# Gate rows and mixing of a decay-attention layer, chunk by chunk, inside the slots of the expert layer ahead of it

**Trace summary.** The page is one execution under the profiler, slowest core; times in us unless marked ns, Lnnn a source line. Parts: engine busy times, 40 slices in busy tenths (PEclk is TensorE's granted clock), DMA queues, the critical chain, the costliest instruction groups (busy, mean ns, idle before and its releaser), DMA issues.

```text
span 517.4 us, 7329 instructions
## 1 busy us (share of the span) xinstructions
PE 344.4 (67%) x2618; PEld 232.9 (45%) x2618; DVE 275.6 (53%) x746; ACT 180.0 (35%) x317; POOL 199.4 (39%) x208
## 2 busy tenths in 40 slices
PE   5899998989879998898984587650812273444300
PEld 4566656555556555554631254350702163434200
DVE  8465866587486866787861124658586020101204
ACT  1456555665656655443532322200100030000000
POOL 4953323333213424201007002334000777888770
PEclk9999999999999999999998555555556585666755
DMA  6860021112111122368512000000201223333337
GB/s 193 321 219 2 1 84 43 47 56 46 39 64 40 41 65 47 84 236 235 170 29 86 6 1 1 0 2 0 81 1 22 62 50 47 46 49 46 30 35 243
DMA packets 28448, 37.13 MB, mean 72 GB/s; under 512 B 7798, under 2 KB 17366, under 8 KB 28156
## 3 DMA queue, kind: packets, MB, share of 16 engines
q1 hardware_dynamic: 20544, 29.77, 19.0%
q0 software_dynamic: 6144, 4.72, 6.3%
q10 hardware_dynamic: 1728, 2.23, 1.3%
HBM read 29.74 MB, written 6.84 MB: 71 GB/s over the span
## 4 chain that ended last, share of the span: by engine, by line
PE 21%; POOL 14%; DVE 12%; issue 6%; DMA 5%; ACT 2%; SPq 0%; ACTq 0%; DVEq 0%; POOLq 0%
POOL sums L1397 8%; POOL slots L1387 5%; PE ps L1199 4%; PE ps L941 3%; PE ps L1224 2%; PE ps L913 1%; PE ps L914 1%; PE ps L1050 1%; PE ps L915 1%; DMA sums_in<-sums 1%; PE ps L1202 1%; PE ps L1587 1%; DMA slots<-slot_rows,slot_row 1%; DVE hT L561 1%; DMA slot_rows<-gsel 1%
## 5 line engine op out<-in xcount | busy, mean ns | idle before, releaser
L417 POOL TENSOR_TENSOR hT<-hact,hbuf 128x512 f32<-128x512 f32 x32 | 42.2, 1319 | 102.1 <-ACT hact L684 90.4
L691 ACT ACTIVATE up_a<-ps,b_sb 128x512 f32<-128x512 f32 x52 | 35.8, 688 | 85.5 <-PE ps L915 85.5
L941 PE MATMUL ps<-hT,wexp_sb 128*128 128x512 f32 x104 | 55.3, 613 | 8.8 <-DVE hT L561 5.4
L913 PE MATMUL ps<-xh,wh 128*128 128x512 f32 x104 | 50.9, 489 | 2.3 <-DVE zbuf L551 2.3
L551 DVE SCALAR_TENSOR_TENSOR zbuf<-ps,b_sb,up_a 128x512 f32<-128x512 f32 x52 | 38.8, 747 | 25.3 <-ACT up_a L691 25.1
L1387 POOL DMA_INDIRECT slots<-slot_rows,slot_row x32 | 31.0, 968 | 43.3 <-issue 43.3
L1499 DVE TENSOR_TENSOR zbuf<-hact,ps 96x512 f32<-96x512 f32 x8 | 5.5, 684 | 71.8 <-PE ps L1587 71.8
L914 PE MATMUL ps<-xl,wh 128*128 128x512 f32 x104 | 41.2, 396 | 0.0
L915 PE MATMUL ps<-xh,wl 128*128 128x512 f32 x104 | 41.0, 394 | 0.0
L1578 PE MATMUL ps<-ident_sb,slots 128*128 128x128 f32 x32 | 8.0, 398 | 46.8 <-DMA slots<-slot_rows,slot_row 46.8
L367 POOL TENSOR_TENSOR ln_rstd<-ln_var,minus_half 128x4 f32<-128x4 f32 x12 | 13.1, 1094 | 56.8 <-DVE ln_var L362 56.7
(11 more groups left out here) (206 smaller groups left out, 763.8 us busy)
## 6 DMA issues: line engine op xcount, KB each, us to landing
wexp_sb<-in_wexp SPq DMA_DIRECT2D x8, 640.0 KB, 7.1
spread<-rw_rows SPq DMA_DIRECT2D x16, 256.0 KB, 3.4
wexp_sb<-in_wexp SPq DMA_DIRECT2D x1, 2496.0 KB, 10.4
sums<-zeros SPq DMA_DIRECT2D x2, 1088.0 KB, 6.4
spread<-rw_rows SPq DMA_DIRECT2D x8, 224.0 KB, 3.1
wl_raw<-in_wexp SPq DMA_DIRECT2D x1, 1664.0 KB, 7.4
spread<-rw_rows SPq DMA_DIRECT2D x8, 192.0 KB, 4.2
spread<-rw_rows SPq DMA_DIRECT2D x8, 160.0 KB, 3.5
```

Source lines behind the costliest of these rows:

```text
L417: pool.tensor_tensor(hT[:, n % 2, :], hact[:, n % 2, :], hbuf[:, n % 2, :], ALU.mult).then_inc(h_ready, 1)
L691: act.activation(up_a[:, n % 2, :], ps[:, UP, :], ACT.Identity, bias=w["b1"][:, k:k + 1]).then_inc(up_ready, 1)
L913: pe.matmul(o, high, xh[:, cols], start=True, stop=False, skip_group_check=True)
L941: pe.matmul(ps[:, DOWN, :], w["wexp0"][:, k, 2 * P:3 * P], hT[:, n % 2, :], start=first, stop=final, skip_group_check=True).then_inc(h_use ...
```

**Timings so far.**

| | us |
|---|---|
| time, median of 3 runs | 523.41 (523.06 to 523.96) |
| the profiled execution, its own time | 520.15 |
| span of the profiled execution | 517.4 |
| TensorE busy in the span | 344.4 |
| VectorE busy in the span | 275.6 |
| GpSimd busy in the span | 199.4 |
| ScalarE busy in the span | 180.0 |
| mean granted TensorE clock, share of full speed | 0.801 |

**Task.**

```python
x = x + cross_attention(layernorm(x), ctx)
x = x + experts_8(layernorm(x))
x = x + decay_attention(layernorm(x), ctx, ctx)     # layer 3
x = x + experts_32(layernorm(x))

def decay_attention(q, k, v):
    xc = concat([q, k, v], -1)
    ig, fg = xc @ igate_kernel + igate_bias, xc @ fgate_kernel + fgate_bias   # the gate rows, 4 heads
    cs = cumsum(log_sigmoid(fg))
    log_D = where(causal, cs - cs.T, -inf) + ig.T
    m = max(log_D, -1)
    C = (q @ k.T / sqrt(32)) * exp(log_D - m)                                 # the mixing, per sequence and head
    h = (C / (max(abs(sum(C, -1)), exp(-m)) + 1e-6)) @ v
    return (h - mean(h)) * rsqrt(var(h) + 1e-5) * outnorm_scale               # per head
```

**Change tried.** The gate rows and the mixing of a chunk become pieces, one for each slot, that the engines do at the end of their slot. The gate rows of chunk c are spread over ten slots that begin at expert step 19 + 13c, and the mixing over eight slots that begin at step 35, 43, 58 and 66; expert tiles take steps 0 to 51, and the down products end at step 53. So rows of chunks 0 to 2 and the mixing of chunks 0 and 1 lie among the expert tiles, and the mixing of chunks 2 and 3 and the rows of chunk 3 behind them. The rows are moved for one chunk at a time, the keys' rows go by DMA straight to where TensorE reads them, the values come by DMA from the context in memory, the products of q and k read their inputs in place, and GpSimd scales and adds the result for chunks 0 to 2. VectorE goes on forming the product of tanh plus one and z from the same step as before. The old loop over the chunks and the old functions for the gate rows are gone. In the diff below, most of the removed code is left out.

```diff
-        LAST_SLOT = FIRST + STEPS + 4
+        MIX_FROM = (35, 43, 58, 66)
+        CONSTANTS_AT = STEPS + 3
+        LAST_SLOT = FIRST + MIX_FROM[CHUNKS - 1] + 8
...
+
+        def rows_at(n):
+
+            c, i = divmod(n - (HT + 4 + DOWN_LAG), HT)
+            return (c, i) if 0 <= c < CHUNKS and i < 10 else (None, None)
+
+        def mixed_at(n):
+
+            for c in reversed(range(CHUNKS)):
+                if n >= MIX_FROM[c]:
+                    return c, n - MIX_FROM[c]
+            return None, None
 
...
+        def chunk_rows(c):
+            return slice(c * SPC * NH, (c + 1) * SPC * NH)
+
         def fused_pool(pool):
+            def mix_root(c):
+                pool.wait_ge(hvar_ready, c + 1)
+                pool.tensor_tensor(hv[:, :], hv[:, :], minus_half[:, :], ALU.pow).then_inc(hrstd_ready, 1)
+
+            def mix_add(c):
+                pool.wait_ge(hrstd_ready, c + 1)
+                pool.tensor_tensor(hn, hn, hv[:, :].unsqueeze(2).to_broadcast([P, TPC * NH, DH]),
+                                   ALU.mult).then_inc(mix_step, 1)
+                pool.wait_ge(mix_step, 2 * c + 1)
+                pool.tensor_tensor(hd, hd, w["out_scale"][:, :].unsqueeze(1).to_broadcast([P, TPC, D]),
+                                   ALU.mult).then_inc(mix_step, 1)
+                pool.wait_ge(mix_step, 2 * c + 2)
+                xc = x[:, chunk_tiles(c), :]
+                pool.tensor_tensor(xc, xc, hd, ALU.add).then_inc(C.x_updated, 1)
+
             def add_bo(c):
                 pool.wait_ge(A.xn_ready, c + 1)
...
                 if t == 2:
                     ln_root(pool, C, c)
+                if n == CONSTANTS_AT:
+                    slot_constants(pool)
+                c, m = mixed_at(n)
+                if m == 6:
+                    mix_root(c)
+                    if c < CHUNKS - 1:
+                        mix_add(c)
 
...
+            def forget_rows(c):
+                R = chunk_rows(c)
+                dve.wait_ge(rows_in, 16 * 2 * (c + 1))
+                dve.scalar_tensor_tensor(t0[R, :], fg_r[R, :], -1.0, fg_r[R, :], ALU.mult,
+                                         ALU.min).then_inc(minus_abs_ready, 1)
+                st.step(dve.tensor_scalar(t1[R, :], fg_r[R, :], 0.0, None, ALU.min))
+
+            def running_rows(c):
+                R = chunk_rows(c)
+                dve.wait_ge(row_act, 2 * (c + 1))
+                st.step(dve.tensor_tensor(t1[R, :], t1[R, :], t0[R, :], ALU.subtract))
+                st.step(dve.tensor_tensor_scan(cum[R, :], ones_r[R, :], t1[R, :], 0.0, ALU.mult, ALU.add))
+                dve.tensor_tensor(g_r[R, :], ig_r[R, :], cum[R, :], ALU.subtract).then_inc(g_ready, 1)
+                dve.wait_ge(g_ready, c + 1)
+                st.step(dve.tensor_tensor_scan(m_r[R, :], g_r[R, :], g_r[R, :], -3e38, ALU.max, ALU.max))
+                dve.tensor_scalar(neg_m[R, :], m_r[R, :], -1.0, None, ALU.mult).then_inc(neg_m_ready, 1)
+                dve.tensor_tensor(t2[R, :], cum[R, :], m_r[R, :], ALU.add).then_inc(row_max_ready, 1)
+
+            def copy_floor(c):
+                dve.wait_ge(en_turned, c + 1)
+                src = ps[0:S, SHARED, 0:SPC * NH].rearrange("s (h p b) -> s p h b", h=NH, b=2)
+                for b2 in range(2):
+                    last = dve.tensor_copy(en_tok[S * b2:S * b2 + S, chunk_tiles(c), :], src[:, :, :, b2])
+                last.then_inc(en_copied, 1)
+
+            def combine(c):
+                dve.wait_ge(dmat_taken, c + 1)
+                dve.wait_ge(qk_ps, 2 * c + 2)
+                for h in range(NH):
+                    at = (h // 2) * TPC * S
+                    qk = ps[:, QK + h % 2, at:at + TPC * S].rearrange("p (j s) -> p j s", s=S)
+                    last = dve.scalar_tensor_tensor(decay[:, :, h, :], qk, float(1 / np.sqrt(np.float32(DH))),
+                                                    decay[:, :, h, :], ALU.mult, ALU.mult)
+                last.then_inc(cmat_ready, 1)
+
+            def divide_and_centre(c):
+                W = DH + 1
+                dve.wait_ge(h_ps, c + 1)
+                o = ps[:, LOGD:LOGD + 2, 0:2 * NH * W].rearrange("p a (n d) -> p a n d", d=W)
+                na = n_a[:, :, :].rearrange("p (a j) h -> p a (j h)", a=2)
+                st.step(dve.tensor_copy(na, o[:, :, :, DH]))
+                st.step(dve.scalar_tensor_tensor(n_b[:, :, :], n_a[:, :, :], -1.0, n_a[:, :, :], ALU.mult, ALU.max))
+                if c == 0:
+                    dve.wait_ge(en_copied, 1)
+                st.step(dve.tensor_tensor(n_a[:, :, :], n_b[:, :, :], en_tok[:, chunk_tiles(c), :], ALU.max))
+                st.step(dve.tensor_scalar(n_b[:, :, :], n_a[:, :, :], MLSTM_EPS, None, ALU.add))
+                st.step(dve.reciprocal(n_a[:, :, :], n_b[:, :, :]))
+                dve.wait_ge(C.x_updated, c + 1)
+                dve.tensor_tensor(ho[:, :, :, :].rearrange("p (a j) h d -> p a (j h) d", a=2), o[:, :, :, 0:DH],
+                                  na.unsqueeze(3).to_broadcast([P, 2, 2 * NH, DH]), ALU.mult).then_inc(h_read, 1)
+                dve.wait_ge(h_read, c + 1)
+
+                st.step(dve.tensor_reduce(hm[:, :], hn, AX.X, ALU.add))
+                st.step(dve.tensor_scalar(hm[:, :], hm[:, :], -1.0 / DH, None, ALU.mult))
+                dve.tensor_tensor(hn, hn, hm[:, :].unsqueeze(2).to_broadcast([P, TPC * NH, DH]),
+                                  ALU.add).then_inc(hc_ready, 1)
+
+            def mix_variance(c):
+                dve.wait_ge(hsq_ready, c + 1)
+                st.step(dve.tensor_reduce(hv[:, :], hsq[:, :, :, :].rearrange("p j h d -> p (j h) d"), AX.X, ALU.add))
+                dve.tensor_scalar(hv[:, :], hv[:, :], 1.0 / DH, LN_EPS, ALU.mult, ALU.add).then_inc(hvar_ready, 1)
+
+            def mix_add(c):
+                dve.wait_ge(C.x_updated, c + 1)
+                for stage in range(CHUNKS):
+                    ln_early(dve, Dl, stage)
+                dve.wait_ge(hrstd_ready, c + 1)
+                st.step(dve.tensor_tensor(hn, hn, hv[:, :].unsqueeze(2).to_broadcast([P, TPC * NH, DH]), ALU.mult))
+                st.step(dve.tensor_tensor(hd, hd, w["out_scale"][:, :].unsqueeze(1).to_broadcast([P, TPC, D]),
+                                          ALU.mult))
+                xc = x[:, chunk_tiles(c), :]
+                dve.tensor_tensor(xc, xc, hd, ALU.add).then_inc(C.x_updated, 1)
+                dve.wait_ge(C.x_updated, c + 2)
+                for stage in range(CHUNKS, LN_EARLY_STAGES):
+                    ln_early(dve, Dl, stage)
+
+            def mix(n):
+                c, i = rows_at(n)
+                if i == 4:
+                    forget_rows(c)
+                if i == 6:
+                    running_rows(c)
+                if i == 9:
+                    copy_floor(c)
+                c, m = mixed_at(n)
+                if m == 2:
+                    combine(c)
+                if m == 4:
+                    divide_and_centre(c)
+                if m == 6:
+                    mix_variance(c)
+                if m == 7 and c == CHUNKS - 1:
+                    mix_add(c)
 
             def finish(s, n):
                 c, i = routed_at(s)
...
             def copy_gates(c):
                 act.wait_ge(gates_ps, c + 1)
-                act.activation(gates[:, chunk_cols(c)], ps[0:GR, 4 + c, :], ACT.Identity,
+                if c == 0:
+                    act.wait_ge(kbd_ready, CHUNKS)
+                else:
+                    act.wait_ge(rows_in, 16 * 2 * c)
+                act.activation(gates[0:GR, :], ps[0:GR, SHARED, :], ACT.Identity,
                                bias=w["gk_bias"][:, :]).then_inc(gates_ready, 1)
+
+            def forget_rows(c):
+                R = chunk_rows(c)
+                act.wait_ge(minus_abs_ready, c + 1)
+                act.activation(t0[R, :], t0[R, :], ACT.Exp).then_inc(row_act, 1)
+                act.wait_ge(row_act, 2 * c + 1)
+                act.activation(t0[R, :], t0[R, :], ACT.Ln, bias=1.0).then_inc(row_act, 1)
+
+            def floor_rows(c):
+                R = chunk_rows(c)
+                act.wait_ge(row_max_ready, c + 1)
+                act.activation(en_r[R, :], t2[R, :], ACT.Exp, scale=-1.0).then_inc(row_ready, 1)
+
+            def decays(c):
+                act.wait_ge(logd_ps, c + 1)
+                act.wait_ge(h_ps, c)
+                act.activation(decay[:, :, :, :].rearrange("p j h s -> p (j h s)"),
+                               ps[:, LOGD:LOGD + 2, :].rearrange("p a n -> p (a n)"),
+                               ACT.Exp).then_inc(dmat_taken, 1)
+
+            def squares(c):
+                act.wait_ge(hc_ready, c + 1)
+                act.activation(hsq[:, :, :, :], ho[:, :, :, :], ACT.Square).then_inc(hsq_ready, 1)
+
+            def mix(n):
+                c, i = rows_at(n)
+                if i == 1:
+                    copy_gates(c)
+                if i == 5:
+                    forget_rows(c)
+                if i == 7:
```

(182 more changed lines are left out.)

120 lines of the change are left out of this document (6 added, 114 removed).

**Forecast.** It took TensorE to bound the expert tiles and no single engine the tail, a chain; 523.4 us less 41 from the tail plus 31.5 in the expert slots (18 mixing, 13.5 gate rows) gave 514 us, range 499 to 528.

**Outcome.** The kernel now needs 2.6% more time.

The changed kernel takes 537.8 us (median of 4 runs, 532.40 to 540.77) against 523.23 us before (519.04 to 523.96, 4 runs); the ratio, from which the longest of the four is left out as a slow run, is 1.0261 (95% interval 1.0145 to 1.0377). A second profile of the changed kernel, of an execution of 534.77 us (span 533.0), shows the same stages; its numbers are given beside the first ones where sizes matter.

The account below looks back on a forecast made before the run.

Parts of the forecast that it names:

- the price of the expert slots: Among the expert tiles: the added pieces cost 31.5 us, 18 for two mixed chunks and 13.5 for three chunks' gate rows.
- most of the pieces add up: In the expert slots: one bank each for up and gate keeps engines close, so most pieces add; 9 us per mixed chunk.
- the strongest way to the other side: Expert slots: pieces add in full, about 15 us per mixed chunk, 6 per chunk's rows; 530 us; slower overall had 0.31.
- 9 us for each of two mixed chunks: Expert slots: mixing a chunk holds about 9.6 us of VectorE and 8.9 of TensorE at half clock, estimated to cost 9.
- TensorE's pieces at full clock: Expert slots: TensorE's part of one mixing period, 8.9 us at half clock, was estimated at 5 to 6 at full clock.
- 4.5 us for the gate rows of each of three chunks, 13.5 us: Expert slots: gate products, small VectorE steps and two 1.28 us table loads per chunk cost about 4.5 us each.
- The tail shorter by 41 us, with 5 us given back for chunk 2: Behind the expert tiles: three periods of 15.24 us leave, 45.7 us; mixing chunk 2 amid chunk 3's rows returns 5.

**Why the prediction was wrong.**

The prediction was 514 us (range 499 to 528): a tail shorter by 41 us against expert slots longer by 31.5 us. The kernel became slower, 537.8 us against 523.2. The step that failed is the price of the expert slots: they grew by 53 to 55 us where the sum had 31.5.

**The main cause.** Work was moved from a tail (from the copy of the last chunk's expert output to the last sum of the mixing), where it took 15 us a chunk, into expert slots whose engines had little time to spare, and it cost more there than it had saved: the expert part, which ends with that copy, grew by 55.3 us (its end moved from 268.24 to 323.50 us) and the tail shrank by 34.1 us (93.0 to 58.9); by a second profile of the changed kernel it was 52.6 and 36.6. Chip runs split the growth. With TensorE's and VectorE's mixing pieces of chunks 0 and 1 almost taken out, the time was 514.7 us, 23.1 us less; with GpSimd's scaling and adding of these two chunks taken out instead, 527.9 us against 536.8 beside it, 8.9 us less. That leaves 21 to 23 us (the two runs were not combined, so this is a remainder, not a measurement): the gate rows of three chunks with their products, VectorE steps and table loads, the rest of the waits, and the clock.

**What was right.** The prediction said that most of the pieces add up, and named as the strongest way to the other side that they add in full, 48 us of slots against a tail shorter by 41, which gives 530 us. Taken out alone, TensorE's pieces were worth 15.5 us (522.3 us) and VectorE's 12.4 us (525.4 us), together 23.1 of these 27.9. The reason that it gave, that the up and the gate product have one PSUM bank each and so neither engine can run far ahead, fits this, but no run changed the banks. Even this way fell short of 537.8 us.

**What failed, term by term.**

- *9 us for each of two mixed chunks.* It was 11.6 us for TensorE's and VectorE's pieces (23.1 / 2), and the step put GpSimd's part at nothing. That part was 8.9 us for two chunks. It is off the path by its own count of work, but its queue runs in order: the root (2.90 us), two scalings and a sum (1.43, 1.29, 1.26 us) stood in front of the root that the next layer norm waits for, and VectorE stood still for 3.96 us.
- *TensorE's pieces at full clock.* The windows below, of the changed kernel (stretch: us; busy PE, PEld, DVE, ACT, POOL; granted clock, DMA share, GB/s), hold the log-decay products of chunk 0 and of chunk 1: the same 16 matmul records but two, 3.4 us at a granted clock of 1.00 (2.4 GHz) and 6.0 us at 0.50 (1.2 GHz). The engine had waited 4.42 us for VectorE shortly before the second. With GpSimd's scaling and adding taken out it waited 0.70 us there, and a pair of these products took 0.69 us instead of 1.22.

```profile
226.00:229.40 3.40, 3.40 (x16) 1.55 (x14) 1.09 (x2) 0.00 (x0) 0.00 (x0) 1.00 0.78 196
...
272.70:278.70 6.00, 6.00 (x14) 2.73 (x14) 0.00 (x0) 0.00 (x0) 0.00 (x0) 0.50 0.18 60
```

- *4.5 us for the gate rows of each of three chunks, 13.5 us.* With TensorE's and VectorE's mixing pieces almost taken out the expert part still ended at 301.0 us, 33 us later than before; even less the 8.9 us of GpSimd about 24 are left. The table loads are not what was missed: without the change of tables the kernel took 534.7 us, within the spread of the changed kernel. No run has split these 24 us. The lengths of the slots in the trace that ends at 301.0 us show where the 33 lie: 4.6 us in the three slots with a chunk's gate products and 6.0 in the three with a change of table, together 10.6 and so not above the 13.5; but 5.4 in the slot behind GpSimd's adding of chunk 0, counted above with GpSimd's part for the most, and 7.2 behind the last copy of an up product, where three pairs of products take 2.07 us each at a granted clock of 0.50 instead of 1.12 at 1.00. So the rows' own steps were not the largest miss; the waits and the lower clock around them had no term in the sum. How much of this the rows cause stays open.
- *The tail shorter by 41 us, with 5 us given back for chunk 2.* It was 34.1 (36.6 by the second profile). VectorE works through its slots in order, and the two steps on chunk 3's gate rows came behind two pieces of chunk 2's mixing. From the issue of the rows' transfer to the first step on them it took 9.9 us (336.05 to 345.99) instead of 4.8 (278.75 to 283.51), right behind the combining of chunk 2, which ends at 345.96; from that step to the scans 7.35 us instead of 2.19, right behind the centring of chunk 2, which ends at 353.31. That is 10.3 us where 5 were allowed.

**What it was not.** To take the product of tanh plus one and z from VectorE does not help: with that product on GpSimd in all tiles the kernel took 535.0 us. The order of GpSimd's queue alone is not the cause either: with the scaling and adding put behind the layer norm's root it took 535.9 us, because VectorE's four steps then ran beside GpSimd's and took 4.00 us instead of 1.11.

**What to carry to other kernels.**

Work that hides nothing in its new place only moves: before putting it into slots where one engine is busy 89% of the time and another 75%, count what every engine of the slot gives up, the nearly idle one too, and let pieces of different engines add; buffers that let the engines run ahead might change that, which no run here tried. A wait of a few microseconds on the busiest engine should be counted with the slower clock that follows it: here 4 us became 8. When a piece of one chunk is put ahead of the next chunk's chain in an in-order queue, the chain waits for everything that the piece waits for.

**What the runs showed of the hardware.**

Some of VectorE's steps stand still while GpSimd's elementwise steps run, rather than being slowed a little. Four VectorE steps that scale 128x128 take 1.11 us alone and 4.00 us when GpSimd's three 128x512 steps run (263.46 to 267.19 us, with the adding put behind the layer norm's root); VectorE's end comes at 267.52, right after GpSimd's last. With the product of tanh plus one and z on GpSimd, a VectorE step of 0.17 us took 1.21 (292.03 to 293.24) and ended right after GpSimd's product (291.93 to 293.21). Not every step is held: in the changed kernel a VectorE product that reads its first input from PSUM keeps its 0.75 us beside a GpSimd step.

```profile
262.93 1.43 POOL L412 TENSOR_TENSOR qT<-qT,hv 128x512 f32<-128x512 f32 x1
...
263.36 0.75 DVE L589 SCALAR_TENSOR_TENSOR zbuf<-ps,b_sb,up_a 128x512 f32<-128x512 f32 x1
```

The Trainium skill, in SBUF — State Buffer, section "SBUF: two separate sides", says that the two engines share a pair of ports, and that of a GpSimd instruction and a VectorE instruction that works in a two-port mode or has two inputs in SBUF, whichever starts first holds the pair for its whole length while the other blocks. These traces agree in that the held steps end with GpSimd's; they do not show the mode of a step.

A change of ScalarE's table took 1.28 us each time (1283 ns for all loads of the changed kernel). The Trainium skill, in ScalarE: Activation LUTs, section "What ACT_TABLE_LOAD costs", gives about 2.66 us for a switch, with a drain of the engine beside the load. The trace of the changed kernel does not show that drain: one load begins at 236.67, right behind the step that ends at 236.65, and the logarithm behind it begins at 237.96.

```profile
236.39 0.26 ACT L845 ACTIVATE row_t<-row_t 32x64 f32<-32x64 f32 x1
236.67 1.28 ACT L847 ACT_TABLE_LOAD   x1
237.96 0.26 ACT L847 ACTIVATE row_t<-row_t 32x64 f32<-32x64 f32 x1
```
